# Graph attention layer, one core: x and masked_x turned by VectorE instead of TensorE

**Profile.** One profiled execution on the slowest core, in us unless ns is written; L12 is line 12 of the kernel. 1 busy time (PEld: TensorE's weight loads), 2 busy tenths in 40 slices (PEclk: granted clock), 3 DMA queues, 4 the chain that ended last, 5 costly groups with the idle time before them and its releaser, 6 DMA issues.

```text
span 857.9 us, 14934 instructions
## 1 busy us (share of the span) xinstructions
PE 841.6 (98%) x4512; PEld 716.9 (84%) x4512; DVE 644.8 (75%) x1359; ACT 432.5 (50%) x717; POOL 169.2 (20%) x200
## 2 busy tenths in 40 slices
PE   7999899999999999999999999999999999999996
PEld 5997788888888888888888888888888888888885
DVE  4777677777887777777887777777877777778765
ACT  2542545555554445555554445555544455555542
POOL 0004021222211221221212221221212211222200
PEclk9999999999999999999999999999999999999998
DMA  7211343332323343332323333432324343432220
GB/s 215 75 47 62 93 105 99 98 98 72 92 76 96 98 104 98 98 97 66 91 77 102 98 104 89 107 84 74 92 76 109 98 104 86 110 76 76 58 56 25
DMA packets 59391, 76.77 MB, mean 89 GB/s; under 512 B 8816, under 2 KB 55280, under 8 KB 59376
## 3 DMA queue, kind: packets, MB, share of 16 engines
q1 hardware_dynamic: 59376, 76.58, 33.8%
HBM read 35.78 MB, written 4.19 MB: 47 GB/s over the span
## 4 chain that ended last, share of the span: by engine, by line
PE 95%; DMA 1%; SPq 1%; DVE 1%; ACT 0%; issue 0%; POOLq 0%; POOL 0%; DVEq 0%
PE ps L541 27%; PE ps L395 16%; PE ps L393 16%; PE ps L394 16%; PE ps L543 14%; PE ps L528 3%; DMA x_in<-in_x_dram 1%; SPq L291 1%; PE ps L429 1%; PE ps L411 1%; DVE turned L834 0%; ACT score L630 0%; DMA score<-turned 0%; DVE pt_lo L841 0%; ACT pt_hi L649 0%
## 5 line engine op out<-in xcount | busy, mean ns | idle before, releaser
L541 PE MATMUL ps<-val,pt_hi 128*128 128x512 f32 x1024 | 377.2, 401 | 1.1 <-DVE pt_lo L841 1.1
L543 PE MATMUL ps<-val,pt_lo 128*128 128x256 f32 x1024 | 287.3, 281 | 0.0
L802 DVE CUSTOM_DVE_ANT_0 score<-ps,score 128x512 f32<-128x512 f32 x256 | 176.4, 690 | 107.3 <-PE ps L395 98.1
L649 ACT ACTIVATE pt_hi<-score 128x512 fp32r<-128x512 f32 x186 | 116.7, 628 | 249.5 <-PE ps L543 224.2
L541 PEld LDWEIGHTS ps<-val,pt_hi 128*128 128x128 f32 x1024 | 192.7, 188 | 44.2 <-DVE pt_lo L841 2.7
L352 POOL TENSOR_SCALAR score<-adj_in 128x1024 f32<-128x1024 uint8 x128 | 134.5, 1051 | 437.7 <-DVE pt_lo L841 236.6
L393 PE MATMUL ps<-kt_hi,mt_hi 128*128 128x512 f32 x512 | 203.9, 398 | 2.1 <-DVE ev L802 2.1
L395 PE MATMUL ps<-kt_hi,mt_lo 128*128 128x512 f32 x512 | 203.3, 397 | 0.0
L394 PE MATMUL ps<-kt_lo,mt_hi 128*128 128x512 f32 x512 | 201.7, 394 | 0.0
L543 PEld LDWEIGHTS ps<-val,pt_lo 128*128 128x128 f32 x1024 | 192.7, 188 | 7.6
L841 DVE TENSOR_TENSOR pt_lo<-score,pt_hi 128x512 fp32r<-128x512 f32 x186 | 126.8, 682 | 30.0 <-ACT pt_hi L649 29.7
(11 more groups left out here) (88 smaller groups left out, 618.9 us busy)
## 6 DMA issues: line engine op xcount, KB each, us to landing
score<-turned SPq DMA_DIRECT2D x372, 96.0 KB, 2.2
adj_in<-in_adj_dram SPq DMA_DIRECT2D x32, 512.0 KB, 3.4
m_in<-in_L_gnn_masked_x_dram SPq DMA_DIRECT2D x16, 256.0 KB, 3.5
x_in<-in_x_dram SPq DMA_DIRECT2D x8, 512.0 KB, 4.1
fin_in<-in_L_gnn_masked_x_dram SPq DMA_DIRECT2D x32, 128.0 KB, 2.1
fin_in<-in_x_dram SPq DMA_DIRECT2D x32, 128.0 KB, 2.1
out_dram<-y SPq DMA_DIRECT2D x32, 128.0 KB, 1.7
raw_wlq<-in_L_gnn_Wlq_dram SPq DMA_DIRECT2D x1, 256.0 KB, 2.9
```

The source lines that it names most:

```text
L541: pe.matmul(ps[:, O_BANK + par, :], pt_hi[g % 2][:, w], val[:, chunk, :], start=(chunk == 0), stop=False, skip_group_check=True)
L543: last = pe.matmul(ps[:, O_BANK + par, 0:D], pt_lo[g % 2][:, w], val[:, chunk, 0:D], start=False, stop=(chunk == N // P - 1), skip_group_c ...
L649: act.activation(by_squares(pt_hi[g % 2][:]), transposed(par, g, g < stayed(i, par)), ACT.Copy).then_inc(pt_hi_ready, 1)
L802: dve.tensor_tensor_reduce(mine, ps[:, S_BANK + j % 2, :], mine, 1.0, LOWEST, ALU.add, ALU.max, ev[par][:, D + 2 + j:D + 3 + j]).then_inc( ...
```

**Old kernel.**

- median of the runs: 859.45 us
- the runs' own times, beside the span below: 858.65, 859.45, 859.89 us
- span of the profiled execution: 857.9 us
- TensorE busy (matmuls): 841.6 us, 98%
- VectorE busy: 644.8 us, 75%
- ScalarE busy: 432.5 us, 50%
- GpSimd busy: 169.2 us, 20%
- packets on the DMA queue: 59376, 76.58 MB, 33.8% of 16 engines
- load of x, one block of 512 KB, issue to landing: 4.1 us (median of 8)
- load of masked_x, one pair of 256 KB, issue to landing: 3.5 us (median of 16)

**Computes.**

```python
scale = 1.0 / sqrt(256)
x_bar = mean(x, axis=0)
lQ = masked_x @ Wlq;  lK = x @ Wlk;  lV = x @ Wlv + blv
gQ = masked_x @ Wgq;  gK = x_bar @ Wgk;  gV = x_bar @ Wgv + bgv
es = masked_x @ Wes;  eV = masked_x @ Wev + bev
local_scores = where(adj, lQ @ lK.T * scale, -1e9)
global_scores = gQ @ gK.T * scale
# one softmax over the 4096 local scores, the global one and es
res = le / denom @ lV + ge / denom * gV + ee / denom * eV
out = layernorm(x + maximum(res, masked_x))
```

**Change tried.** The loads of x and masked_x fetch 32x32 squares, in runs of 128 bytes of the source, and put each row of squares on the quarter of the partitions where its transpose belongs; each load is four DMAs. VectorE then turns all squares of a block with one instruction, from `x_in` to the new single tile `x_t`, or in place in `m_in`. TensorE's transposes of both are gone. `xs_lo` is computed by GpSimd from `x_t`, and `mt_hi` and `mt_lo` from `m_in`. masked_x is loaded again once the second tile of the pair has been split.

```diff
--- before.py
+++ after.py
@@ -121,13 +121,13 @@
         gv = sb("gv", [P, D], F32)
         minus_half = sb("minus_half", [P, 1], F32)
         adj_in = [sb("adj_in0", [P, N], U8)]
-        m_in = sb("m_in", [P, 2, D], F32)
+        m_in = sb("m_in", [P, C, 2, P], F32)
         mt_hi = [sb(f"mt_hi{k}", [P, C, P], F32R) for k in range(2)]
         mt_lo = [sb(f"mt_lo{k}", [P, C, P], F32R) for k in range(2)]


         prep = ExitStack()
-        x_in = [sb(f"x_in{k}", [P, SUB, D], F32, prep) for k in range(2)]
+        x_in = [sb(f"x_in{k}", [P, C, KEYS // B, B], F32, prep) for k in range(2)]
         xs_hi = [sb(f"xs_hi{k}", [P, C, KEYS], F32R, prep) for k in range(2)]
         xs_lo = [sb(f"xs_lo{k}", [P, C, KEYS], F32R, prep) for k in range(2)]
         raw = {k: sb(f"raw_{k}", [P, C, D], F32, prep) for k in ("wlq", "wlk", "wlv")}
@@ -147,6 +147,7 @@
         xtot = sb("xtot", [P, C], F32, prep)
         xmean = sb("xmean", [P, C, P], F32, prep)
         gk = sb("gk", [P, C], F32, prep)
+        x_t = sb("x_t", [P, C, KEYS], F32, prep)
         prep.close()
         score = [sb(f"score{k}", [P, N], F32) for k in range(2)]
         ev = [sb(f"ev{k}", [P, D + 2 + BLOCKS], F32) for k in range(2)]
@@ -225,8 +226,8 @@

         block = ctx.enter_context(nc.Block())

-        x_blocks = x.rearrange("(b a p) d -> b p a d", a=SUB, p=P)
-        m_pairs = masked_x.rearrange("(i a p) d -> i p a d", a=2, p=P)
+        x_squares = x.rearrange("(b g j) (c a i) -> b a j c g i", g=KEYS // B, j=B, c=C, a=QUADS)
+        m_squares = masked_x.rearrange("(u g j) (c a i) -> u a j c g i", g=2 * QUADS, j=B, c=C, a=QUADS)
         m_tiles = masked_x.rearrange("(t p) d -> t p d", p=P)
         x_tiles = x.rearrange("(t p) d -> t p d", p=P)
         adj_tiles = adj.rearrange("(t p) n -> t p n", p=P)
@@ -258,12 +259,18 @@
         @block.sync
         def _(sp):
             def load_x(b, par, i):
-                sp.dma_start(x_in[par][:], x_blocks[b]).then_inc(x_loaded[par], 16)
+                for a in range(QUADS):
+                    sp.dma_start(x_in[par][a * B:(a + 1) * B], x_squares[b][a]).then_inc(x_loaded[par], 16)
+
+            def load_m(i):
+                rows = m_in[:].rearrange("p c a (b i) -> p c (a b) i", i=B)
+                for a in range(QUADS):
+                    sp.dma_start(rows[a * B:(a + 1) * B], m_squares[i][a]).then_inc(m_loaded, 16)

             sp.dma_start(raw["wlq"][:], rows_by_chunk(wlq)).then_inc(wlq_loaded, 16)
             sp.dma_start(raw["wlk"][:], rows_by_chunk(wlk)).then_inc(wlk_loaded, 16)
-            sp.dma_start(m_in[:], m_pairs[0]).then_inc(m_loaded, 16)
             load_x(0, 0, 0)
+            load_m(0)
             sp.dma_start(raw["wlv"][:], rows_by_chunk(wlv)).then_inc(wv_loaded, 16)
             sp.dma_start(blv_all[:], one_row(blv).to_broadcast([P, D])).then_inc(wv_loaded, 16)
             sp.dma_start(bev_all[:, 0:D], one_row(bev).to_broadcast([P, D])).then_inc(wv_loaded, 16)
@@ -300,8 +307,9 @@
                     at_least(sp, bias_ready, PIECES * (t + 1))
                     sp.dma_start(adj_in[par][:], adj_tiles[t + 2]).then_inc(adj_loaded[par], 16)
                     if par == 0:
-                        sp.wait_ge(mt_ready, i + 1)
-                        sp.dma_start(m_in[:], m_pairs[i + 1]).then_inc(m_loaded, 16)
+                        sp.wait_ge(mt_split, 2 * i + 2)
+                        keep_apart(sp)
+                        load_m(i + 1)
                 if exists(vi):
                     if isinstance(i, int) and t == 1:
                         sp.wait_ge(prep_dve, PREP_DVE)
@@ -333,6 +341,17 @@
             gp.memset(minus_half[:], -0.5).then_inc(consts_ready, 1)
             gp.memset(bev_all[:, D:D + 2], 0.0).then_inc(consts_ready, 1)

+
+            def x_lo(b, par):
+
+                gp.wait_ge(xs_hi_ready, b + 1)
+                keep_apart(gp)
+                gp.tensor_tensor(xs_lo[par][:], x_t[:], xs_hi[par][:].bitcast(F32),
+                                 ALU.subtract).then_inc(xs_ready, 1)
+
+            with gp.Fori(0, BLOCKS // 2) as i:
+                x_lo(2 * i, 0)
+                x_lo(2 * i + 1, 1)

             def bias(i, par, piece):
                 t = 2 * i + par
@@ -402,33 +421,12 @@
                                             w[:, r, cc * P:(cc + 1) * P], ident[:])
                 return last

-            def transpose_masked_x(i):
-
-                pe.wait_ge(m_loaded, 16 * (i + 1))
-                at_least(pe, mt_split, 2 * i)
-                for cc in range(C):
-                    for a in range(2):
-                        last = pe.transpose(ps[:, M_BANK, cc * D + a * P:cc * D + (a + 1) * P],
-                                            m_in[:, a, cc * P:(cc + 1) * P], ident[:])
-                last.then_inc(mt_ready, 1)
-
-
             pe.wait_ge(consts_ready, 2)
             pe.wait_ge(wlq_loaded, 16)
             transpose_weight(raw["wlq"], 4)
             pe.wait_ge(wlk_loaded, 16)
             transpose_weight(raw["wlk"], 5).then_inc(prep_pe, 1)
-            transpose_masked_x(0)
-
-
-            def x_transpose(b, par, i):
-                pe.wait_ge(x_loaded[par], 16 * (i + 1))
-                at_least(pe, xs_ready, b - 1)
-                for cc in range(C):
-                    for a in range(SUB):
-                        last = pe.transpose(ps[:, 2 * par + cc, a * P:(a + 1) * P],
-                                            x_in[par][:, a, cc * P:(cc + 1) * P], ident[:])
-                last.then_inc(xt_ready, 1)
+

             def values(b, par):

@@ -453,7 +451,6 @@
                                             cc == C - 1)
                 last.then_inc(k_ready, 1)

-            x_transpose(0, 0, 0)
             pe.wait_ge(prep_dve, DVE_WT)
             for r in range(C):
                 for cc in range(C):
@@ -461,16 +458,12 @@
                                      wq_t[:, cc, :], start=(cc == 0), stop=(cc == C - 1))
             last.then_inc(prep_pe, 1)
             pe.wait_ge(prep_dve, DVE_WV)
-            x_transpose(1, 1, 0)
             values(0, 0)
             pe.wait_ge(prep_dve, DVE_A)
-            pe.wait_ge(mt_split, 2)
             keys(0, 0)
             with pe.Fori(0, BLOCKS // 2 - 1) as i:
-                x_transpose(2 * i + 2, 0, i + 1)
                 values(2 * i + 1, 1)
                 keys(2 * i + 1, 1)
-                x_transpose(2 * i + 3, 1, i + 1)
                 values(2 * i + 2, 0)
                 keys(2 * i + 2, 0)
             values(BLOCKS - 1, 1)
@@ -568,8 +561,6 @@
                     global_key(j)
                 if j == 4 and exists(i):
                     self_values(i, par)
-                if par == 1 and j == 2 and exists(i) and exists(i + 1):
-                    transpose_masked_x(i + 1)

             def pair(i):
                 for par in range(2):
@@ -590,7 +581,7 @@
                 act.wait_ge(xt_ready, b + 1)
                 at_least(act, k_ready, b - 1)
                 for cc in range(C):
-                    last = act.activation(xs_hi[par][:, cc, :], ps[:, 2 * par + cc, :], ACT.Copy,
+                    last = act.activation(xs_hi[par][:, cc, :], x_t[:, cc, :], ACT.Copy,
                                           accum_out=xsum[:, cc, bass.ds(b, 1)])
                 last.then_inc(xs_hi_ready, 1)

@@ -674,10 +665,16 @@

         @block.vector
         def _(dve):
+            def turn_masked_x(i):
+
+                dve.wait_ge(m_loaded, 16 * QUADS * (i + 1))
+                whole = m_in[:].rearrange("p c a n -> p (c a n)")
+                dve.transpose(whole, whole).then_inc(mt_ready, 1)
+
             def split_masked_x(i, par):

                 t = 2 * i + par
-                mine = ps[:, M_BANK, :].rearrange("p (c n) -> p c n", c=C)[:, :, par * P:(par + 1) * P]
+                mine = m_in[:, :, par, :]
                 dve.wait_ge(mt_ready, i + 1)
                 if not isinstance(i, int) or i > 0:
                     dve.wait_ge(s_ready, BLOCKS * (t - 1))
@@ -714,11 +711,12 @@
             at(DVE_WV)


-            def x_lo(b, par):
-
-                dve.wait_ge(xs_hi_ready, b + 1)
-                dve.tensor_tensor(xs_lo[par][:], ps[:, 2 * par:2 * par + 2, :],
-                                  xs_hi[par][:].bitcast(F32), ALU.subtract).then_inc(xs_ready, 1)
+            def x_turn(b, par, i):
+
+                dve.wait_ge(x_loaded[par], 16 * QUADS * (i + 1))
+                at_least(dve, xs_ready, b)
+                dve.transpose(x_t[:].rearrange("p c n -> p (c n)"),
+                              x_in[par][:].rearrange("p c g n -> p (c g n)")).then_inc(xt_ready, 1)

             def v_add(b):

@@ -741,25 +739,26 @@
                 dve.tensor_tensor(kt_lo[:, :, cols], ps[:, M_BANK:M_BANK + 2, :],
                                   kt_hi[:, :, cols].bitcast(F32), ALU.subtract).then_inc(k_split, 1)

-            x_lo(0, 0)
+            x_turn(0, 0, 0)
             dve.wait_ge(prep_pe, 2)
```

(8 more changed lines are left out.)

**Estimate beforehand.** TensorE was taken to set the pace before the change, and the loads of x to lengthen the first stage after it. 859.5 + 11 (loads) + 2 (contention) - 6 (main stage) = 866.5 us; predicted 867, range 856 to 893.

**Effect.** The kernel now needs 0.8% more time.

The changed kernel takes 865.97 us (median of 4 runs, 865.49 to 867.83) against 859.07 us (858.65 to 859.89) for the kernel before on the same chip: a ratio of 1.008, 95% interval 1.0066 to 1.0094, so it is slower by 0.8%, 6.9 us. The profiled execution took 865.84 us, its span is 863.7 us.

The account below looks back on a forecast made before the run.

Parts of the forecast that it names:

- 2 for contention: Across the kernel: contention between GpSimd and VectorE adds 2 us to the sum.
- TensorE sets the pace before the change, at 6.5 us a block: While x is prepared, TensorE is busy for all 13.00 us of a stretch, getting through about two blocks of 44 matmuls.
- the 5.7 forecast: Preparation of x: without the eight transposes of x TensorE would need 0.8 us less, 5.7 us a block.
- The main stage wins 6 us: Main stage: each of 15 pairs of tiles loses four transposes, 0.4 us, on a TensorE that is never free.
- The ring of the prediction: Preparation of x: kt_hi, kt_lo, turn, xs_hi, GpSimd's subtraction, values and keys take 13 us and hops for two blocks, 6.7 each.
- The loads keep the queues busy until 67 us: First stage: 128-byte packets make a block's load 6.5 us; the last block ends at 77 us against 66, 11 us lost.
- The start gives away 4 to 8 us of this: Start of the first stage: with wv_hi already waiting 4.95 us for its load, 4 to 8 of the 11 us go here.
- The other side: First stage: with cheap 128-byte packets only the ring holds; start and ring lose about 4 us against 6 won; chance faster 0.20.

**Why the prediction was right, and which of its steps was wrong.**

The prediction was 867 us (856 to 893), slower; the kernel took 865.97 us. The direction and the total were right, but the largest term of the sum was put down to the wrong cause, and the total came out so near by luck: 13 us were forecast as lost in the first stage, 11 for the loads of x and 2 for contention, and 12.8 were lost, but for other reasons.

**The main cause.** The change lengthens the first stage by 12.8 us (the first score is masked at 81.81 us instead of 68.98) and shortens the main stage by 7.0 us (781.9 instead of 788.9): 5.8 us more span. Of the 12.8 us, 6.9 are lost before VectorE adds the bias of block 0, and 5.8 in the seven blocks after it, because a block takes 7.37 us instead of 6.5. These 5.8 us come from moving `xs_lo` to GpSimd: with `xs_lo` computed by VectorE again and everything else as changed, those seven blocks took 43.7 us instead of 50.0 (44.2 before the change), and the kernel 858.87 us against 859.70 for the kernel before beside it. Of the 5.8 us, 3.1 are GpSimd's pass holding a subtraction of VectorE, and 2.7 are the longer way of a block from engine to engine.

**TensorE sets the pace before the change, at 6.5 us a block: right.** It was busy 15.00 of 15 us there, and 11.75 of 15 after, which at 7.37 us a block is 5.8 us of work in each, near the 5.7 forecast.

**The main stage wins 6 us, since 15 pairs lose four transposes each: right.** It won 7.0 us. With the masked_x part of the change alone the main stage took 782.4 us instead of 788.9, and the kernel 856.49 us against 859.70, which is faster (ratio 0.996, 0.9947 to 0.9972). The split of masked_x is held by GpSimd's masks there (`mt_hi` 1.10 us beside one, 0.29 in the first stage without), but no wait of TensorE in the main stage is for it. The masked_x part alone won less than its 6.5 us because it also delayed the first stage by 4.05 us.

**The ring of a block takes 6.7 us, and 2 us in all are added for contention: a ring that is there, but not the one that set the pace.** The ring of the prediction goes around two blocks: `kt_hi`, `kt_lo`, turn, `xs_hi`, GpSimd's pass, then TensorE's values and keys. A block measured 7.37 us. GpSimd's pass took the 2.4 us I had taken for it (2.34 to 2.37). What was missing is that VectorE's subtraction of two SBUF tiles, the small part of the values, runs beside that pass, takes 2.38 us instead of 1.23, and stands in front of `kt_lo` and the next turn. That closes a shorter ring, of one block and without TensorE: turn to `xs_hi` 1.34 us, to the pass 1.48, the pass 2.36, the rest of the held subtraction 1.01, `kt_lo` to the next turn 1.14, together 7.33 us, as measured. With one operand of the subtraction taken from two idle PSUM banks it took 1.22 us beside the same pass, a block 6.85 us, and the kernel 863.71 us against 859.83 for the kernel before beside it. So the holding is worth 3.1 us in the seven blocks, not 2, and the ring of the prediction alone is 6.85 us, close to the 6.7.

The Trainium skill has the rule for this, in "SBUF — State Buffer", Who interferes with whom: a VectorE instruction with two SBUF inputs contends with a GpSimd instruction that reads SBUF, and whichever comes second waits until the first has ended. By that rule the 2.38 us are about 1.2 us of waiting and 1.2 of work, and the trace agrees: GpSimd's pass ends at 57.4 us and the subtraction at 58.5. It agrees on the other side as well: with one operand in PSUM nothing was held. I could have worked this term out before the run.

**The loads keep the queues busy until 67 us, and this loses 11 us: wrong.** This is the step that failed. I put a block of x at 6.5 us of the 16 engines, a value picked between counting bytes alone and packets alone. It took 2.9 to 3.3 us (0.42 of 30 us for 4.4 blocks, 0.46 of 15 us for 2.1), less than half the time of a block, and the queues were all but idle from 60 us on (0.02 busy, then 0.00). In the changed kernel no turn waited for a load of x; the only wait in front of one was 2.7 us for `xs_lo`. With x in runs of 1 KB the seven blocks took 50.5 us, no less than in runs of 128 bytes, and with these same small loads but `xs_lo` on VectorE they took 43.7. A value picked between two far bounds was no estimate, and the 67 us are not its sum either: 8 x 6.5 + 3 + 7 is 62, and nothing was given for the rest. Even a doubled load was hidden behind a ring of 7 us.

**The start gives away 4 to 8 us of this: right in size, mostly wrong in cause.** It was 6.9. TensorE's first product of the values started 5.6 us later, at 20.15 us instead of 14.59. The weights of the values account for 1.6 of them (`wv_hi` at 13.71 us, 12.12 before). The turn (1.25 us) and `xs_hi` (1.5) used to be done by that time and now come after the weights, and GpSimd's pass takes 2.34 us where VectorE's took 1.22. Then the products of block 0 came at half pace (granted clock 0.50 until 23.7 us), from first to last 4.5 us instead of 2.9. From the start of the last of them to the bias it was 0.8 us, against 1.2 before: `mt_lo` was held by GpSimd and took 2.55 us, but most of that passed while TensorE was still at work on the products. With block 0 turned before the weights are waited for, TensorE started at 15.27 us and the kernel took 864.34 us, 4.5 us over the kernel before beside it instead of 6.9. So the order explains 2.4 us; block 1 of x, which was turned only at 17.7 us after waiting for its load, and the `mt_lo` held behind it kept the rest.

**The other side, 857 us if packets of 128 bytes cost little over their bytes: its condition held well enough, its outcome did not.** The loads were hidden, and the kernel still ended at 866 us, since the ring and the start cost 12.8 us and not 4, the holding in the ring among them. Two errors met: 11 us put on the loads, of which at most the 1.6 us of the late weights could be theirs, and a ring and start that cost more than was put on them.

What stays open is why the weights came later: with the masked_x part alone `wv_hi` already started at 13.90 us, and with x in long runs at 13.93, so the short runs of x are not needed for it. What the lower clock costs by itself was not run apart from the wait before it.

**What to carry to other kernels.**

Before work is moved to GpSimd, list what VectorE runs beside it. In these traces VectorE's subtractions of two SBUF tiles and its casts from SBUF to SBUF were held until GpSimd's instruction ended, so price each at its own time plus what is left of GpSimd's pass. Then draw the ring again with this waiting as a step of its own: here it closed a ring of one block (7.33 us) that the order of the waits in the program doesn't show. A freed TensorE gains only where TensorE still never waits after the change: 7 us in the main stage here, nothing in the first stage, where each block now passes through four engines in turn. When one change has two parts with different stages, price and time each part by itself; here the masked_x part alone is faster (856.49 us), and the x part takes that back and more.

**What the runs showed of the hardware.**

- GpSimd's subtraction of 1024 float32 columns takes 2.34 to 2.41 us, VectorE's 1.22, a factor of 1.9 to 2.0. The Trainium skill, "GPSIMD Engine Reference", Elementwise — side-by-side cycle accounting, gives 4497 ns for an addition over 2048 columns and a factor of 1.96. Half of 4497 ns is an estimate of 2.25 us for 1024 columns, so the traces agree within 0.2 us.
- GpSimd's pass was not lengthened where it held VectorE; all of the delay fell on the instruction that started second (2.38 instead of 1.23 us, 2.55 instead of 0.42). A cast of a 128x256 piece from SBUF was held too, by a GpSimd instruction with one input: 1.10 us instead of 0.29.
- Eight times as many packets for the same bytes cost about twice the time of the DMA engines (2.9 to 3.3 us a block instead of 1.55 to 1.6), and one such load of 128 KB kept SyncE's queue for 0.58 us at least, against 0.38 us for one of 512 KB in 1 KB packets.
- After waits of 9.5, 4.25 and 3.1 us, in three kernels, TensorE came back at half its pace. In the trace of the kernel with x in long runs the granted clock reads 1.00 from 14 to 26 us although 256 columns came every 0.21 us until 25.6 us and every 0.12 us later, so the distance of the matmuls is the better witness there.
